# One list of steps for each of three engines in place of one list for all

## The chip, the cores and the metric

The kernel runs on one core of a Trainium2 chip. A core has four engines that matter here, each with an instruction queue of its own that it works off in order: TensorE (PE) multiplies matrices into the PSUM banks, VectorE (DVE) does elementwise work, scans and searches, ScalarE (ACT) evaluates functions, GpSimd (POOL) issues the gathers. They are kept in step by semaphores alone: an instruction waits until a counter has reached a value, and everything behind it on its engine waits too. The metric is the device time of one execution in microseconds, the median of several.

## The reference, cut to what matters

64 images, each with a text of 77 tokens, are embedded and sent through a small network. For one image:

```python
h = concat([patches @ W + b,                 # 36 image tokens of width 64
            text(x_txt)])                    # 77 text tokens: embedding, a decaying memory (scan),
                                             # layernorm, 4 layers of layernorm - W1 - gelu - W2
n = layernorm(h)                             # 113 tokens
h = h + mamba_forward_and_backward(n)        # conv, silu, softplus(dt), 16 states per channel:
                                             # state = exp(dt * A) * state + dt * B * x;  y = sum(state * C)
n = layernorm(h)
q = n @ Wq                                   # 8 heads
rows, w = product_keys(n)                    # top 16 of 64 twice, top 16 of their sums, softmax: per head
k, v = sum over 16 of w * table[rows]        # 32,768 rows of 128 numbers, keys and values side by side
out = h + causal_softmax(q k) v @ Wo
```

## The kernel before, in words

Nothing is tiled over images: each is worked off whole, and the work is pipelined over images. One pass over the pipeline is called a turn. In turn n seven stages run beside each other, each a Python generator that emits its instructions step by step:

- T, the text of image n+2 (17 steps, lines 457, 889, 1093): T0 tokens, embedding and `u`; T1 the memory scan; T2 `xt`; T3 centre and variance; T4 the normalized text; then three steps for each of four layers, T5 to T16: centre and variance (T5, T8, T11, T14), `hn`, hidden matmul, gelu and output matmul (T6, T9, T12, T15), the new `xt` and the next mean (T7, T10, T13, T16). T16 on TensorE is the `stream`: patches and head of the text.
- M, the mamba of image n+1 (15 steps, lines 508, 914, 1147): M0 mean, M1 centre and variance, M2 `xz`, M3 conv, M4 silu and on TensorE `dt_pre` and `bc`, M5 the split of `bc` and `dt`, M6 and M7 the state rows (a `b` multiply and a scan per group of four states, eight groups), M8 and M9 the `c` multiplies and the sum over the states, M10 `y` and `merged`, M11 and M12 the second layernorm, M13 `n2` and on TensorE the similarities `sims`, M14 the `heads` (q).
- K, the keys of image n+1 (15 steps, lines 622, 981, 1252), nearly all on VectorE: K0 to K4 the top 16 of each half and their places, K5 to K9 the candidates and their top 16, K10 ranks, K11 and K12 the chosen places (`found`), K13 weights; then on TensorE the `lend` sum and two transposes (also called K13), and on VectorE K14: `rows` (what GpSimd gathers by) and `spread`.
- D, one head's sum over the whole table for image n (12 steps, lines 760, 998, 1270): D0 to D3 on VectorE make `counts`; D3 on TensorE transposes them, D4 to D11 run two of 16 units each, in which TensorE fills a row bank and VectorE multiplies twice.
- L, the gathered sums of image n (12 steps, line 1301): L0 begins with the 32 matmuls of `dense_sum`; then each step multiplies half a chunk of gathered tiles, chunks c0 to c5 (99 tiles in eight chunks: 14, 14, 14, 14, 11, 11, 11, 10). H is the same for chunks c6 and c7 of image n-1 (4 steps). On ScalarE, L7 and H3 copy the sums (`low`, `high`).
- A, the attention of image n-1 (4 steps, lines 817, 1036, 1336): `sim`, masked softmax and `vw`, transposes, output.

GpSimd follows no list: for each image it waits for `rows`, and issues 99 indirect DMAs (line 426), each chunk when the sums of the image before have freed it.

`turn` (line 344) makes the generators, walks through the string `TURN` (line 105), and for each letter takes the next step of that stage. VectorE, ScalarE and TensorE each walk through the same string; a step in which an engine has nothing to do is an empty `yield`. The loop (line 372) holds two turns, 30 times, with four turns ahead of it and three behind. Two waits tie one turn to the next: M0 on TensorE waits for `spread` (line 1162), and GpSimd for `rows` (line 419). `Signal` (line 78) counts the steps of one semaphore, and asserts that they are issued in the order of its list.

Of the kernel before, what the change touches and what calls it, by code (L numbers as in the profile page):

```python
# [17 lines left out]
T = NI + NT  # L18
# [10 lines left out]
H = 8  # L29
# [90 lines left out]
def fused_embed_kernel(nc, x, tokens, wide_d, slim_d, table, out):  # L120
    with ExitStack() as ctx:
# [114 lines left out]
        wexp = sb("wexp", [T, H, TOP])  # L236
# [38 lines left out]
        def decay_cols(g):  # L275
# [43 lines left out]
                       + [f"decay_{d}{g}" for d in "fb" for g in range(NS // NG)]  # L319
                       + ["square2", "log2", "rstd2"])  # L320
        mix_p = signal("mix_p", ["mean", "var", "xz", "dt_pre", "bc"]
                       + ["b_f0", "b_f1", "b_f2", "b_f3", "b_b0", "b_b1", "b_b2", "b_b3"]
                       + ["c_f0", "c_f1", "c_f2", "c_f3", "c_b0", "c_b1", "c_b2", "c_b3"]
                       + ["y", "merged", "mean2", "var2"])
        key_p = signal("key_p", ["sims0", "sims1", "heads", "lend", "rows_turn", "wts_turn"])
        key_a = signal("key_a", ["heads", "wexp", "lend"])
        den_v = signal("den_v", ["own_sims", "top_less", "e1n", "hi", "rest", "mid", "last", "lo", "same_rank", "count",
# [15 lines left out]

        def turn(stages, n, i):

# [13 lines left out]
            if not isinstance(n, int) or n >= 1:  # L359
                running["H"] = sums_high(*last)  # L360
                running["A"] = attend(*last)
            for name in TURN.split():
                if name in running:
                    next(running[name])
            for steps in running.values():
                assert next(steps, "done") == "done"

        def schedule(eng, *stages):

            for n in range(-2, 2):  # L370
                turn(stages, n, n // 2)
            with eng.Fori(1, B // 2 - 1) as i:
                turn(stages, LoopTurn(i * 2, 0), i)
                turn(stages, LoopTurn(i * 2 + 1, 1), i)
            for n in range(B - 2, B + 1):
                turn(stages, n, n // 2)

# [61 lines left out]
        def _(v):  # L439
# [182 lines left out]
            def keys(b, p, k):  # L622

                groups = [(q, h) for q in range(2) for h in range(H)]
                for q in range(2):
                    v.wait_ge(*key_p.at(b, f"sims{q}"))
                    v.nop(nofuse=True)
                    ins = v.tensor_copy(own_sims[:, q, :], sims[q][:, RH, :])
                    if q == 1:
                        ins.then_inc(*den_v.of("own_sims"))  # L630
                    for h in range(H):
                        ins = v.max(topv[:, q, h, 0:8], sims[q][:, h, :])
# [184 lines left out]
            def attend(b, p, k):  # L817
# [22 lines left out]
                yield  # L840

            schedule(v, text, mix, keys, dense, sums_low, sums_high, attend)

        @block.scalar
        def _(a):
# [67 lines left out]
            def mix(b, p, k):  # L914
# [55 lines left out]
                yield  # L970
                a.wait_ge(*key_p.at(b, "heads"))
                if not first(b, 2):
                    a.wait_ge(*att_p.at(b - 2, "sim"))
                for c in range(2):
                    ins = a.activation(qT[:, p, 4 * c:4 * c + 4, :],
                                       (mix_bank, wide_bank)[c][0:64, 0:4 * T].rearrange("d (h t) -> d h t", h=4),
                                       ACT.Copy, scale=float(E) ** -0.5)
                ins.then_inc(*key_a.of("heads"))
                yield
# [84 lines left out]
        def _(t):  # L1064
# [82 lines left out]
            def mix(b, p, k):  # L1147
# [301 lines left out]
```

## Time and profile before

| | |
|---|---|
| median of 3 runs | 9447.3 us (9442.2 to 9455.17) |
| the profiled execution, its own time | 9445.08 us |
| its span | 9443.1 us |
| PE, PEld, DVE, ACT, POOL busy | 72%, 64%, 69%, 28%, 64% of the span |
| granted clock of TensorE, mean | 0.646 of full speed |

The span runs from the first instruction to the last of the profiled execution. A busy share is a mean over all stages of a turn; what an engine waits for shows in the idle time before an instruction, in brackets at the end of a timeline's row, with the instruction whose semaphore came last.
### The profile page before, as it was taken

What the parts mean: (1) busy time and instruction counts of PE and PEld (TensorE: products, weight loads), DVE (VectorE), ACT (ScalarE), POOL (GpSimd) and SP (SyncE); (2) the same over time, 40 slices, a digit from 0 to 9 for tenths busy, and PEclk for the clock granted to TensorE, in tenths of its full rate; (3) what the DMA queues carried; (4) which work ended last, traced back from release to release, by engine and by line L of the source; (5) the groups of instructions that cost most, each with busy time, mean ns of one, the idle gap of its engine ahead of it and who ended that gap; (6) DMA issues with size and microseconds to landing.
All of it is one profiled execution on the core that took longest, in us unless ns stands there. A gap on an engine that the chain in (4) does not pass through costs nothing.

```text
span 9443.1 us, 143221 instructions
## 1 busy us (share of the span) xinstructions
PE 6764.1 (72%) x42008; PEld 6022.9 (64%) x42008; DVE 6539.3 (69%) x22984; ACT 2631.8 (28%) x7114; POOL 6014.1 (64%) x6344
## 2 busy tenths in 40 slices
PE   4777777767777777677777776777777767777775
PEld 3666666666666666666666666666666666666665
DVE  5767767776677677776776776767767767676674
ACT  3222222222222222222222222222232222222320
POOL 2666666666666666666666666666666666666666
PEclk7656656666666666666666665666666666666666
DMA  1111111111111111111111111111111111111111
GB/s 41 48 49 45 48 48 46 49 46 46 50 46 46 49 46 50 46 46 49 46 46 50 46 49 45 46 50 46 45 50 46 50 46 46 49 46 45 51 44 48
DMA packets 233706, 444.10 MB, mean 47 GB/s; under 512 B 118976, under 2 KB 131264, under 8 KB 232640
## 3 DMA queue, kind: packets, MB, share of 16 engines
q0 software_dynamic: 202752, 415.64, 16.0%
q1 hardware_dynamic: 22784, 16.10, 0.8%
q8 instruction: 409, 6.70, 0.3%
q14 instruction: 465, 3.81, 0.1%
q10 hardware_dynamic: 7296, 1.85, 0.1%
HBM read 431.33 MB, written 1.85 MB: 46 GB/s over the span
## 4 chain that ended last, share of the span: by engine, by line
PE 39%; DVE 34%; issue 16%; ACT 7%; POOL 2%; DVEq 1%; DMA 0%; ACTq 0%; POOLq 0%; SPq 0%
PE head_bank L1068 14%; PE row_bank L1068 7%; PE text_bank L1068 6%; PE wide_bank L1068 6%; DVE state L564 5%; PE mix_bank L1068 3%; DVE state L726 3%; DVE state L722 3%; DVE dense_w L803 2%; POOL G L426 2%; ACT L905 2%; ACT hid L905 2%; PE hidden_bank L1068 2%; DVE state L789 1%; DVE pos L693 1%
## 5 line engine op out<-in xcount | busy, mean ns | idle before, releaser
L426 POOL DMA_INDIRECT G<-table,rows x6336 | 6004.5, 948 | 3385.0 <-issue 1903.2
L1068 PE MATMUL head_bank<-spread,G 128*128 128x128 f32 x12672 | 1838.2, 308 | 45.9 <-DMA G<-table,rows 45.9
L1068 PEld LDWEIGHTS head_bank<-spread,G 128*128 128x128 f32 x12672 | 1754.1, 223 | 58.9 <-issue 58.9
L803 DVE SCALAR_TENSOR_TENSOR dense_w<-row_bank,e1T 128x226 f32<-128x226 f32 x1024 | 398.6, 389 | 666.5 <-PE row_bank L1068 666.3
L1068 PE MATMUL row_bank<-bc_parts,own_row 128*128 128x113 bf16 x4096 | 535.4, 295 | 419.6 <-DVE state L574 394.0
L1068 PEld LDWEIGHTS row_bank<-bc_parts,own_row 128*128 128x128 bf16 x4096 | 375.8, 138 | 564.9 <-DVE state L574 486.1
L590 DVE TENSOR_TENSOR state<-state,row_bank 128x452 f32<-128x452 f32 x512 | 302.1, 621 | 583.9 <-PE row_bank L1068 583.9
L1068 PE MATMUL text_bank<-hid,wide 128*128 128x77 f32 x2048 | 455.1, 392 | 312.6 <-ACT hid L905 312.6
L1068 PEld LDWEIGHTS text_bank<-hid,wide 128*128 128x128 f32 x2048 | 405.5, 294 | 363.3 <-ACT hid L905 363.1
L1068 PE MATMUL hidden_bank<-hn,wide 128*128 128x77 f32 x2048 | 440.6, 385 | 244.1 <-DVE hn L500 244.1
L1068 PEld LDWEIGHTS hidden_bank<-hn,wide 128*128 128x128 f32 x2048 | 408.8, 296 | 281.7 <-DVE hn L500 264.7
L1068 PE MATMUL head_bank<-dense_w,dense_tab 128*128 128x113 f32 x4096 | 581.6, 313 | 0.4 <-issue 0.4
L1068 PEld LDWEIGHTS head_bank<-dense_w,dense_tab 128*128 128x128 f32 x4096 | 570.3, 228 | 18.0 <-issue 18.0
L1068 PE MATMUL row_bank<-countsT,pick_key 128*128 128x113 bf16 x2048 | 411.4, 276 | 122.0 <-DVE dense_w L807 120.2
L1068 PE MATMUL text_bank<-sq,wide 128*128 128x77 f32 x640 | 172.2, 360 | 450.1 <-ACT sq L859 450.1
L1068 PEld LDWEIGHTS text_bank<-sq,wide 128*128 128x128 f32 x640 | 123.6, 242 | 504.5 <-ACT sq L859 453.6
L859 ACT ACTIVATE sq<-cen 128x77 f32<-128x77 f32 x320 | 83.9, 262 | 1268.1 <-DVE cen L494 1264.5
L807 DVE TENSOR_TENSOR dense_w<-dense_w,row_bank 128x226 f32<-128x226 f32 x1024 | 400.0, 391 | 36.4
L1068 PE MATMUL row_bank<-partsT,pick_row 128*128 128x113 bf16 x2048 | 421.9, 281 | 0.0
L905 ACT ACTIVATE hid<-hidden_bank,wide 128x77 f32<-128x77 f32 x1024 | 248.1, 326 | 612.1 <-PE hidden_bank L1068 610.6
L960 ACT ACTIVATE mix_bank<-dt,a_neg 128x112 f32<-128x112 f32 x1024 | 303.7, 344 | 393.6 <-DVE wide_bank L552 331.4
L1068 PEld LDWEIGHTS row_bank<-countsT,pick_key 128*128 128x128 bf16 x2048 | 299.1, 150 | 174.5 <-issue 172.8
(230 smaller groups left out, 13578.3 us busy)
## 6 DMA issues: line engine op xcount, KB each, us to landing
G<-table,rows POOLq DMA_INDIRECT x6336, 2.5
xin<-patches SPq DMA_DIRECT2D x64, 108.0 KB, 2.3
wide<-wide_w SPq DMA_DIRECT2D x1, 3761.0 KB, 13.0
tok_i<-tokens SPq DMA_DIRECT2D x64, 38.5 KB, 3.2
dense_tab<-table SPq DMA_DIRECT2D x2, 1024.0 KB, 21.4
fused<-res ACTq DMA_DIRECT2D x64, 28.2 KB
slim<-slim_w SPq DMA_DIRECT2D x1, 528.5 KB, 15.1
```

Of the source, the lines that this page charges most:

```text
L426: g.indirect_dma_start(out=G[:, j, :], out_offset=None, in_=table, in_offset=bass.IndirectOffsetOnAxis(ap=rows[:, p, t:t + 1], axis=0)).th ...
L564: v.tensor_tensor_scan(h_ap, decay_bank[g % 2][:, 0:NG * T], h_ap, 0.0, ALU.mult, ALU.add).then_inc(*mix_v.of(f"scan_{d}{g}"))
L590: v.tensor_tensor(hg, hg, cb, ALU.mult).then_inc(*mix_v.of(f"c_{d}{g}"))
L693: ins = v.max_index(pos[:, h, 8:16], best[:, h, 8:16], cleft[:, h, :])
L722: v.tensor_tensor(hit[:, :, :], fa[:, q, 0:GP].unsqueeze(2).to_broadcast([T, GP, TOP]), W('iota16')[0:T].unsqueeze(1).to_broadcast([T, GP, ...
L726: v.tensor_tensor(hit4, hit4, topf[:, q, 0:RH, :].unsqueeze(2).to_broadcast([T, RH, TOP, TOP]), ALU.mult).then_inc(*key_v.of(f"pick{q}"))
L789: v.tensor_tensor(same_key, same_key, rank_w.unsqueeze(2).to_broadcast([T, 2, NK, TOP]), ALU.mult).then_inc(*den_v.of("ranked"))
L803: v.scalar_tensor_tensor(out=part, in0=both[:, 0], scalar=float(TOP), in1=e1T[:, :].unsqueeze(1).to_broadcast([128, UNIT, T]), op0=ALU.is_ ...
L807: v.tensor_tensor(part, part, both[:, 1], ALU.mult).then_inc(*den_v.of(f"w{u}"))
L905: ins = a.activation(hid[:, c, :], hidden_bank[:, c * NT:(c + 1) * NT], ACT.Gelu, bias=col('b1', i * FC + c))
L960: ins = a.activation(decay_of(g)[:, n, 1:T], dt[:, r, 1:T], ACT.Exp, scale=a_neg[:, c:c + 1])
L1068: return t.matmul(o, lhsT, rhs, start=start, stop=stop)
```

## The change: three lists

`TURN` is replaced by `TURN_V`, `TURN_A` and `TURN_P`, and `turn` and `schedule` take the list as an argument. The number of steps of each stage stays, and so does every instruction. Within a stage the order stays as well. Three steps of the M stage (`sims0`, `sims1`, `heads`) move from the counters of K to those of M, since a list may now have M14 behind K9 on one engine.

```diff
-TURN = """M T D M D T M D H D M T D H D D M T D H D T D H D D A M T A M M A T M M A T M T M M T M M
+TURN_V = """D T M D H L H A D D T M D M L D L T D D D M T D H D M T A T M L D T H M A M M
...
+TURN_A = """K T H T D T D H D M H D M M A K M H T M T K A L T D D M M T D K M T M A K M M
...
+TURN_P = """K H D H T K D D D M T D M D K M D T D D H D H D T K M K A M T A D T M M T M A
...
-                       + ["square2", "log2", "rstd2"])
+                       + ["square2", "log2", "rstd2", "heads"])
...
-                       + ["y", "merged", "mean2", "var2"])
-        key_p = signal("key_p", ["sims0", "sims1", "heads", "lend", "rows_turn", "wts_turn"])
-        key_a = signal("key_a", ["heads", "wexp", "lend"])
+                       + ["y", "merged", "mean2", "var2", "sims0", "sims1", "heads"])
+        key_p = signal("key_p", ["lend", "rows_turn", "wts_turn"])
+        key_a = signal("key_a", ["wexp", "lend"])
...
-        def turn(stages, n, i):
+        def turn(order, stages, n, i):
...
-            for name in TURN.split():
+            for name in order.split():
...
-        def schedule(eng, *stages):
+        def schedule(eng, order, *stages):
...
-                    v.wait_ge(*key_p.at(b, f"sims{q}"))
+                    v.wait_ge(*mix_p.at(b, f"sims{q}"))
...
-            schedule(v, text, mix, keys, dense, sums_low, sums_high, attend)
+            schedule(v, TURN_V, text, mix, keys, dense, sums_low, sums_high, attend)
...
-                a.wait_ge(*key_p.at(b, "heads"))
+                a.wait_ge(*mix_p.at(b, "heads"))
...
-                ins.then_inc(*key_a.of("heads"))
+                ins.then_inc(*mix_a.of("heads"))
...
-                        ins.then_inc(*key_p.of(f"sims{c // 2}"))
+                        ins.then_inc(*mix_p.of(f"sims{c // 2}"))
...
-                ins.then_inc(*key_p.of("heads"))
+                ins.then_inc(*mix_p.of("heads"))
...
-                t.wait_ge(*key_a.at(b, "heads"))
+                t.wait_ge(*mix_a.at(b, "heads"))
```

Written out, with the empty steps left out, the lists are these (before, all engines; then each engine now):

```
before: M0 T0 D0 M1 D1 T1 M2 D2 H0 D3 M3 T2 D4 H1 D5 D6 M4 T3 D7 H2 D8 T4 D9 H3 D10 D11 A0 M5 T5 A1 M6 M7 A2 T6
        M8 M9 A3 T7 M10 T8 M11 M12 T9 M13 M14 L0 L1 T10 K0 K1 L2 K2 K3 K4 T11 L3 K5 L4 K6 K7 L5 T12 K8 L6 K9 L7
        K10 L8 T13 K11 L9 T14 L10 K12 L11 T15 K13 K14 T16  (at the end an engine takes only what it has of these)
DVE:    D0 T0 D1 D2 D3 T1 M1 D4 M2 D5 T2 D6 D7 D8 M3 T3 D9 D10 M4 T4 A1 T5 M5 D11 T6 M6 A2 M7 M8 T7 M9 M10 T8
        M11 M12 T9 M13 K0 K1 K2 K3 K4 T10 K5 K6 T11 K7 T12 K8 K9 T13 K10 T14 K11 T15 K12 K13 T16 K14
ACT:    T0 M0 D3 M1 M2 M3 H3 T3 M4 A1 T5 M5 M6 T6 M7 A2 T8 M12 T9 A3 T11 T12 K9 M14 T14 T15 K13 L7
PE:     H0 H1 T0 D3 M0 T1 D4 M1 D5 M2 D6 T2 D7 D8 H2 D9 H3 D10 T3 A0 M4 T4 A1 D11 T5 M5 M6 T6 M7 A2 M8 M9 T7 A3
        M10 T8 M11 M12 M13 T9 L0 T10 L1 T11 L2 T12 M14 T13 L3 T14 L4 L5 L6 L7 L8 T15 K13 T16 L9 L10 L11
```

TensorE, end of a turn and beginning of the next. Before: the stream (`xin`, `xt`), then the mean of M0 (`hT`), the embedding of T0 (`onehot`, `xe`), M1 (`msq`).

```order
L1266 MATMUL wide_bank<-wide,vals 128x113
L1068 MATMUL hidden_bank<-xin,wide 64x36 x6
L1068 MATMUL hidden_bank<-xt,wide 64x77
L1068 MATMUL mix_bank<-hT,slim 64x113
L1068 MATMUL text_bank<-onehot,slim 128x77
L1068 MATMUL text_bank<-xe,wide 128x77
L1068 MATMUL mix_bank<-msq,slim 64x113
```

The same place now (`spread,G` are gathered tiles, `e_parts`, `counts` and `e1n` the transposes of D3):

```order
L1072 MATMUL hidden_bank<-xin,wide 64x36 x6
L1072 MATMUL hidden_bank<-xt,wide 64x77
L1072 MATMUL head_bank<-spread,G 128x128 x25
L1072 MATMUL head_bank<-spread,G 128x120
L1072 MATMUL head_bank<-spread,G 128x112
L1072 MATMUL head_bank<-spread,G 128x104
L1072 MATMUL text_bank<-onehot,slim 128x77
L1072 MATMUL text_bank<-xe,wide 128x77
L1072 MATMUL row_bank<-ident_bf,e_parts 128x113 x2
L1285 MATMUL row_bank<-wide,counts 128x113
L1286 MATMUL row_bank<-wide,e1n 128x113
L1072 MATMUL mix_bank<-hT,slim 64x113
```

28 tiles stand between the stream and T0: L9, L10 and L11 of this turn (17), H0 and H1 of the next (11). M0 has moved behind T0 and behind D3.

TensorE, at the state rows. Before: the row groups of M5 to M7 (`own_row`), T6 (`hn`, `hid`), then M8 and M9 (`own_row`, `state`).

```order
L1068 MATMUL row_bank<-bc_parts,own_row 128x113 x8
L1068 MATMUL text_bank<-sq,wide 128x77
L1068 MATMUL row_bank<-bc_parts,own_row 128x113 x32
L1068 MATMUL hidden_bank<-hn,wide 128x77 x4
L1068 MATMUL text_bank<-hid,wide 128x77 x4
L1068 MATMUL row_bank<-bc_parts,own_row 128x113 x16
L1068 MATMUL wide_bank<-state,wide 128x113 x4
```

The same place now:

```order
L1072 MATMUL text_bank<-sq,wide 128x77
L1072 MATMUL row_bank<-bc_parts,own_row 128x113 x24
L1072 MATMUL hidden_bank<-hn,wide 128x77 x4
L1072 MATMUL text_bank<-hid,wide 128x77 x4
L1072 MATMUL row_bank<-bc_parts,own_row 128x113 x32
L1072 MATMUL wide_bank<-state,wide 128x113 x4
```

T6 has moved ahead of M7: before, 10 row groups (40 matmuls) stood ahead of it and 4 behind it before the states are summed, now 6 and 8.

VectorE, end of a turn. Before: K11 and K12 (`state`, `state`, `found`), then T15 (`sq`, `hn`) and K13.

```order
L729 TENSOR_REDUCE found<-state 113x112
L494 TENSOR_TENSOR cen<-xt,text_bank 128x77
L722 TENSOR_TENSOR state<-row_bank,wide 113x1792
L726 TENSOR_TENSOR state<-state,row_bank 113x1792
L729 TENSOR_REDUCE found<-state 113x112
L498 TENSOR_TENSOR sq<-cen,rstd 128x77
L500 TENSOR_SCALAR hn<-sq,wide 128x77
L733 SCALAR_TENSOR_TENSOR flat<-found 113x112
```

Now:

```order
L733 TENSOR_REDUCE found<-state 113x112
L502 TENSOR_TENSOR sq<-cen,rstd 128x77
L504 TENSOR_SCALAR hn<-sq,wide 128x77
L726 TENSOR_TENSOR state<-row_bank,wide 113x1792
L730 TENSOR_TENSOR state<-state,row_bank 113x1792
L733 TENSOR_REDUCE found<-state 113x112
L737 SCALAR_TENSOR_TENSOR flat<-found 113x112
```

T15 has moved ahead of K12, and T14 (`cen`) ahead of K11.

## Rows read from the trace of the kernel before

**Rows 1.** The page, busy time of each engine, share, instructions.

```profile
PE 6764.1 (72%) x42008; PEld 6022.9 (64%) x42008; DVE 6539.3 (69%) x22984; ACT 2631.8 (28%) x7114; POOL 6014.1 (64%) x6344
```

**Rows 2.** Waits: engine, line, awaited; us in total, times, longest.

```profile
POOL G L426 <- issue: 1903.2, 6245, 0.3
POOL G L426 <- DVE rows L751: 1473.3, 63, 160.1
DVE rows L751 <- PE mix_bank L1265: 468.1, 64, 7.4
```

**Rows 3.** Instructions by tile: `rows`, then the gathers `G`.

```profile
L751 DVE CAST rows<-mix_bank x64: 275/276/277, 184.8 to 9286.0; 128x113 int32<-128x113 f32 x64
L426 POOL DMA_INDIRECT G<-table,rows x6336: 938/944/1387, 186.0 to 9414.5; - x198
```

**Rows 4.** Four stretches of one turn: length, busy time by engine, clock, DMA.

```profile
4962.60:5005.40 42.80, 29.46 (x175) 25.12 (x174) 31.84 (x82) 11.05 (x37) 32.44 (x35) 0.58 0.21 55
5005.40:5040.30 34.90, 22.46 (x145) 19.75 (x144) 23.85 (x38) 13.37 (x36) 26.37 (x29) 0.56 0.19 53
5040.30:5054.60 14.30, 11.44 (x44) 8.82 (x45) 5.41 (x30) 5.44 (x13) 10.95 (x12) 0.59 0.22 58
5054.60:5104.60 50.00, 39.52 (x287) 37.82 (x285) 39.56 (x211) 11.23 (x26) 24.12 (x26) 0.81 0.13 35
```

**Rows 5.** Timeline of VectorE: start, duration, line, tiles, idle before and releaser.

```profile
4961.30 0.28 DVE L751 CAST rows<-mix_bank 128x113 int32<-128x113 f32 x1 [7.37 <-PE mix_bank L1265]
4961.51 1.10 DVE L755 TENSOR_TENSOR spread<-wide_bank,wide 128x904 f32<-128x904 f32 x1
...
4973.65 0.58 DVE L523 TENSOR_SCALAR pre<-xpad,wide 128x113 f32<-128x113 f32 x2
...
5005.42 1.16 DVE L574 TENSOR_TENSOR state<-dtx,row_bank 128x452 f32<-128x452 f32 x2
...
5030.24 1.16 DVE L590 TENSOR_TENSOR state<-state,row_bank 128x452 f32<-128x452 f32 x2 [6.27 <-PE row_bank L1068]
...
5045.18 0.27 DVE L618 TENSOR_TENSOR n2T<-mcen,mrstd 64x113 f32<-64x113 f32 x1 [1.33 <-ACT mrstd L863]
...
5068.83 0.24 DVE L494 TENSOR_TENSOR cen<-xt,text_bank 128x77 f32<-128x77 f32 x1 [2.12 <-PE text_bank L1068]
...
5096.93 0.28 DVE L743 TENSOR_TENSOR vals<-wexp,wrec 113x112 f32<-113x112 f32 x1
5104.58 0.28 DVE L751 CAST rows<-mix_bank 128x113 int32<-128x113 f32 x1 [7.38 <-PE mix_bank L1265]
...
5251.31 0.28 DVE L751 CAST rows<-mix_bank 128x113 int32<-128x113 f32 x1 [7.38 <-PE mix_bank L1265]
```

**Rows 6.** Timeline of PE, same columns: front, middle and end of the turn.

```profile
4964.07 0.60 PE L1068 MATMUL mix_bank<-hT,slim 64*64 64x113 f32 x2 [0.68 <-ACT hT L918]
...
4965.64 0.71 PE L1068 MATMUL text_bank<-xe,wide 128*128 128x77 f32 x2 [0.33 <-ACT xe L893]
...
5049.40 3.75 PE L1068 MATMUL row_bank<-wide,n2T 64*113 64x256 f32 x8
...
5096.03 1.99 PE L1068 MATMUL hidden_bank<-hn,wide 128*128 128x77 f32 x8 [3.77 <-DVE hn L500]
...
5100.86 2.79 PE L1068 MATMUL wide_bank<-vals,wide 113*113 113x32 f32 x14
...
5110.25 0.61 PE L1068 MATMUL mix_bank<-hT,slim 64*64 64x113 f32 x2 [3.58 <-issue]
```

**Rows 7.** PE in two stretches of gathered tiles alone: length, busy, clock, DMA.

```profile
4971.50:4974.10 2.60, 2.50 (x10) 0.50 0.21 58
5070.40:5075.30 4.90, 4.89 (x42) 1.00 0.21 54
```

**Rows 8.** PE in two stretches, all instructions: unbroken work, then the turn's end.

```profile
5049.40:5060.00 10.60, 10.60 (x42) 0.50 0.20 54
...
5091.00:5104.60 13.60, 8.39 (x39) 0.50 0.00 1
```

More of the change, by code:

```diff
@@ L99, in __init__ @@
         self.value, self.parity = value, parity
-TURN = """M T D M D T M D H D M T D H D D M T D H D T D H D D A M T A M M A T M M A T M T M M T M M
-          L L T K K L K K K T K L L K K L T K L L K L K T L K L T K L T K K T"""
+TURN_V = """D T M D H L H A D D T M D M L D L T D D D M T D H D M T A T M L D T H M A M M
+            T M A M L L T M L M T L M K K K L K K L M T L K K T K T K K T K T K L T K K T K"""
+TURN_A = """K T H T D T D H D M H D M M A K M H T M T K A L T D D M M T D K M T M A K M M
+            L T M L M T L L K K K K D A T T M T K K M T L T T K D D L K D K T D L K L L L L"""
+TURN_P = """K H D H T K D D D M T D M D K M D T D D H D H D T K M K A M T A D T M M T M A
+            M M T A M T K M M M K T L T L T L K T M T K K L T L L L L K K L K T K T L K L L"""
 def idle(steps):
@@ L366, in turn @@
                 assert next(steps, "done") == "done"
-        def schedule(eng, *stages):
+        def schedule(eng, order, *stages):
             for n in range(-2, 2):
-                turn(stages, n, n // 2)
+                turn(order, stages, n, n // 2)
             with eng.Fori(1, B // 2 - 1) as i:
-                turn(stages, LoopTurn(i * 2, 0), i)
-                turn(stages, LoopTurn(i * 2 + 1, 1), i)
+                turn(order, stages, LoopTurn(i * 2, 0), i)
+                turn(order, stages, LoopTurn(i * 2 + 1, 1), i)
             for n in range(B - 2, B + 1):
-                turn(stages, n, n // 2)
+                turn(order, stages, n, n // 2)
         def first(b, n=1):
@@ L1056, in attend @@
                 yield
-            schedule(a, text, mix, keys, dense, sums_low, sums_high, attend)
+            schedule(a, TURN_A, text, mix, keys, dense, sums_low, sums_high, attend)
             for p in range(2):
@@ L1364, in attend @@
                 yield
-            schedule(t, text, mix, keys, dense, sums_low, sums_high, attend)
+            schedule(t, TURN_P, text, mix, keys, dense, sums_low, sums_high, attend)
 def kernel(**inputs):
```

## The prediction

> **What bounds the kernel now.** I read the page first: no engine is full. PE is busy 72% of the span, VectorE 69%, GpSimd 64% [rows 1]. So the order of the work, and what each engine waits for, sets the time. The waits come next: GpSimd waits 1473.3 us in all for `rows`, and 1903.2 us go in steps of 0.3 between its own gathers; VectorE waits 468.1 us for the transpose ahead of `rows` [rows 2]. A gather takes 0.948 us (6004.5 us busy for 6336 of them by the page) and 0.30 us to the next, so an image takes 99 x 1.25 = 124 us on GpSimd. `rows` is written every (9286.0 - 184.8) / 63 = 144.5 us [rows 3]. GpSimd therefore has some 20 us to spare in each turn and bounds nothing.
>
> What does bound is a chain that closes on itself. M0 waits for `spread`, and M0 to M14 and K0 to K14 of an image all stand in one turn, each step handing over to the next between PE, ScalarE and VectorE. The period of a turn is the time from one `rows` to the next: 143.3 us (4961.30 to 5104.58), and 146.7 us (to 5251.31) where the loop's back edge lies between [rows 5]. There PE's M0 stands 3.58 us idle with no releaser shown [rows 6]. I take the edge as unchanged, since each engine jumps once per two turns in both kernels.
>
> I cut the turn without an edge at four events, from the end of `spread` (4962.6) on. Leg A, 42.8 us, to the first `b` multiply of M6 (5005.4); leg B, 34.9, to the end of M9's reduction (5040.3); leg C, 14.3, to the end of K0 (5054.6); leg D, 50.0 + 1.3 for `rows` and `spread` [rows 4, 5]. VectorE is busy 31.8, 23.9, 5.4 and 39.6 us of them [rows 4], so no leg is at its floor, and what counts is which wait of each leg goes.
>
> **The change, leg by leg.** No instruction is added or taken away, and durations stay. The moved signals cost nothing: as many waits and increments as before, on other counters. What lies off this path is ScalarE (28% busy); its L7 copy now stands behind K13, where nothing waits for it until the attention of the next turn.
>
> Leg B. PE's T6 stood between M7 and M8: hidden matmul, gelu on ScalarE, output matmul. VectorE's third `c` multiply stood idle 6.27 us for it [rows 5]. Now T6 stands ahead of M7, while VectorE has the last scan of M6 (1.1), the softmax's end A2 (2.3) and the first `b` multiplies and scans of M7 left, some 6.8 us that need no new row group from PE, against some 5.2 us that T6 takes. The wait goes, but T7's add (0.3) and half-clock matmuls at the end give some back: -5.5. Bounds: -6.5 (all of the wait and the 0.2 behind it) and 0 (the next `b` row groups come as late as the `c` row groups did).
>
> Leg C. `n2` ends at 5045.45 [rows 5], but the similarities start at 5049.40 [rows 6]: T9 stands ahead of them on PE. Now M13 comes first: -3.9, with 0.2 back for a `mean2` behind one more PE step: -3.7. Bounds -4.0 and 0. T9 then delays nothing: `x1` (T10) is wanted by VectorE only after K4, some 12 us later.
>
> Leg D. Two waits stand in it: 2.12 us before T11 and 7.38 us before `rows` [rows 5]. The second arises as VectorE does K12 (6.04 us of three instructions of about 2 us) before T15's `hn`, so that T15's matmuls on PE start at 5096.03, take until 5100.86, and only then comes K13's `lend`; from there to `rows` it is 3.7 us (5104.58 - 5100.86) [rows 5, 6]. Now `hn` of T15 comes before K12, and T15's 4.8 us on PE lie under K12. What is left is `lend` and the transposes behind the weights: 3.7 of the 7.38 stay, 3.7 go. For T11 I count 1.0 of 2.12 left, since PE has the 32 matmuls of `dense_sum` and 7 tiles ahead of T10 in place of 14 tiles, but begins them later than before by T9's time. Sum: -4.8. Bounds -9.5 (both waits gone) and 0 (both return). PE can do it: between T14 and T15 it has 33 tiles, 7.5 us at 0.226 us a tile (4.74 us for 21 of them, from the first to the next instruction) [rows 7], under VectorE's K11 of 6 us and what is left of K10. A loss in legs B to D would need VectorE to wait for a step that now stands later on PE; those are T9 and M14 alone, and their results are wanted some 12 us later (`x1`) and only by K13's `lend` (the heads).
>
> Leg A is where the change may lose. L9 to L11, H0 and H1, 28 tiles, now stand on PE between the stream and T0, and M0 behind T0 and D3. Before, M0 starts 1.5 us after `spread` (4964.07) [rows 6]. Five tiles at the half clock (granted 0.50) took 2.34 us from their first to the next instruction, 0.468 each; at 1.00 it is 0.226 [rows 7]. The stream ends 0.8 us after `spread` as it does without an edge now. So the tiles end at 13.9 us at 1.2 GHz, at 7.1 us at 2.4 GHz. T0 adds 1.7 us (4964.61 to 4966.35, its first matmul following M0's at once) [rows 6], D3 another 0.7; M0 starts at 16.3 us at 1.2 GHz. VectorE in that time does D0, T0, D1, D2, D3: from the end of `spread` to the conv (4973.65) are 11.0 us [rows 5], less 1.3 for T16, M1, T1 and M2, so `counts` is there at 9.7 us. At 2.4 GHz that is the later one, and M0 starts at 10.3 us.
>
> What is given back: D1 to D3 no longer lie between M1 and the conv. From M0 to M6 it was 41.4 us (4964.07 to 5005.42). Laid out by steps with the same durations it is now, at 1.2 GHz: M0, M1, statistics and M2 on VectorE 4.1 us; D5 to D8, T2 and the wait for `xz` 6.9; conv 2.3; D9, D10 over the gate's three functions, and silu, 4.2; T3, `sim` and `dt_pre` on PE 6.1; the rest of the softmax's A1, ScalarE's dt functions and M5 3.5; D11 behind `vw` and T6 3.5. Sum 30.6, and 29.6 at 2.4 GHz. So leg A is 46.9 at one clock and 39.9 at the other, against 42.8: +4.1 or -2.9. I take 45.0, +2.2, nearer to the half clock: before, PE worked 10.6 us without a break at 0.50 (5049.4 to 5060), and the last 13.6 us of a turn, with waits in them, ran at 0.50 too [rows 8].
>
> The Trainium skill ("TensorE: Matmul & The Clock Gate", "What's actually happening") says the slow clock is the default and that activity lifts it. By that rule the moved block, which follows `lend` and the stream unbroken, would soon run at 2.4 GHz; that is rival 3.
>
> Hand-overs between engines that my layout has too short: +1.0. Sum: +2.2 - 5.5 - 3.7 - 4.8 + 1.0 = -10.8 us a turn. 63 periods give -680 us; the 184.8 us ahead of the first `rows` and the 157 us behind the last are taken as they are. The profiled execution's 9445.1 us less 680 are 8765; the median shown stands 2 us above that execution, so 8767 us.
>
> **The rivals.**
>
> 1. Slower: the 28 tiles are not covered. M0 starts at 16.3 us instead of 1.5, and M0 to M6 stays as long as it is, since PE's waits for VectorE (sim, `vw`, the units) take the place of D1 to D3. Leg A +14.9, the others -14.0 and +1.0: +1.9 a turn, 63 x 1.9 = +120, 9567 us. It decides from the point where M0 to M6 exceeds some 39.5 us. For it: a half clock at this place, and PE now does T3, `sim`, `dt_pre`, `vw` in a row. Against: 6.8 us of VectorE work have left this path for sure.
>
> 2. Half of it: leg D gives nothing, because PE, behind by T9 and the heads (now between T12 and T13), comes late to T13 to T15 and the wait before `rows` returns. +2.2 - 5.5 - 3.7 + 1.0 = -6.0, 9067 us. For it: leg D has the fullest PE (37.8 us of weight loads in 50) [rows 4].
>
> 3. PE at 2.4 GHz through the moved tiles. Leg A -2.9: -15.9 a turn, 8443 us. Against it: [rows 8].
>
> 4. GpSimd becomes the bound. A turn can't be shorter than 124 us: 63 x (144.5 - 124) = 1290 less, 8155 us. My turn is 132.5, so the other engines would have to be 8 us better than laid out. Gathers are early enough otherwise: chunk 5 is issued 97 us after `rows`, and L9 comes 130 us after.
>
> 5. No change, 9445 us: the waits go elsewhere and the closed chain keeps its length.
>
> **How the numbers follow.** Forecast 0.50, with a range of its own of 8600 to 8950 (leg A at either clock, legs B to D off by a quarter); rival 1: 0.10; 2: 0.17; 3: 0.14; 4: 0.05; 5: 0.04. Leaving out 1, 4 and 5 (0.19) and holding rivals 2 and 3, the range is 8420 to 9130. About 0.2% is what a measurement of this kernel can tell from no change. Faster 0.86, same 0.04, slower 0.10.
>
> **What the changed profile would show.** `rows` every 132 us or so without an edge, GpSimd's wait for it down from 20 to some 9 us a turn; no wait of 6 us before the `c` multiplies; similarities right behind `n2`; 3 to 4 us in place of 7.38 before `rows`; a block of 56 records of tiles at the head of the turn, whose clock tells between the forecast and rival 3. I am wrong if M6 starts later than 50 us after `spread`, if the wait before `rows` stays at 7 us, or if PE waits there for gathers.

## The result, and the profile after

The changed kernel takes 8177.5 us (median of 4 runs, 8176.35 to 8181.59) against 9446.7 us of the kernel before (median of 4, 9442.2 to 9455.17): a ratio of 0.8655, 95% interval 0.8641 to 0.8669. The prediction was 8767 us with a range of 8420 to 9130. The direction was right; the gain is almost twice the one predicted, and the time lies below the range, beside the rival that had been given a chance of 0.05, GpSimd as the bound (8155 us).

The profiled execution (8181.59 us, span 8179.8 us, mean granted clock 0.681) answers to [rows 1 to 3] so. First the page: each engine's busy time, share and instructions, then the chain that ended last, shares of the span by engine.

```profile
PE 6603.0 (81%) x42008; PEld 5911.4 (72%) x42008; DVE 6563.5 (80%) x22984; ACT 2629.7 (32%) x7114; POOL 6057.3 (74%) x6344
...
POOL 63%; issue 22%; DVE 7%; PE 6%; ACT 1%; DMA 0%; POOLq 0%; DVEq 0%; SPq 0%; ACTq 0%
```

The page's busy shares point at PE and VectorE, but the chain runs on GpSimd. The waits say why (engine, line, awaited: us in total, times, longest; lines of this kernel are those of before + 4):

```profile
POOL G L430 <- issue: 1927.6, 6327, 0.3
PE head_bank L1072 <- DMA G<-table,rows: 257.7, 65, 11.9
DVE rows L755 <- PE mix_bank L1269: 200.5, 64, 3.8
DVE state L594 <- PE row_bank L1072: 150.9, 127, 1.6
POOL G L430 <- DVE rows L755: 148.2, 1, 148.2
```

GpSimd waits for `rows` once, at the very start, where before it waited 63 times [rows 2]. From then on it issues gathers without a break, and PE now waits for them, 257.7 us in all. The two groups by tile give the periods:

```profile
L430 POOL DMA_INDIRECT G<-table,rows x6336: 940/945/1918, 174.2 to 8151.0; - x198
L755 DVE CAST rows<-mix_bank x64: 275/277/278, 173.0 to 8005.9; 128x113 int32<-128x113 f32 x64
```

`rows` comes every (8005.9 - 173.0) / 63 = 124.3 us, before 144.5 [rows 3]: 20.1 less, times 63 = 1268 us. The stretch ahead of the first `rows` is 11.8 us shorter (173.0 for 184.8), the one behind the last 16.8 longer (173.9 for 157.1); together these are the 1263.3 us between the two spans. A gather to the next is (8151.0 - 174.2) / 6335 = 1.259 us, so 99 of them take 124.6 us. That is the period, but for the first turns, which are shorter (118.3 us from the first `rows` to the second): in them the gathers fall behind. By the trace an image's first gather starts 1.2 us after its `rows` at the start, and 19 to 25 us after it from the eleventh image on. The busy share of POOL, 74%, does not show it, since the 0.3 us from one gather to the next are not counted as busy.

The four legs of a turn without a loop edge, cut as in [rows 4] (length, busy time by engine, clock, DMA):

```profile
4269.80:4308.80 39.00, 35.35 (x222) 31.55 (x220) 32.48 (x83) 10.85 (x35) 29.56 (x32) 0.63 0.22 57
4308.80:4336.40 27.60, 20.16 (x135) 17.36 (x133) 23.59 (x36) 13.19 (x38) 20.90 (x23) 0.57 0.21 53
4336.40:4346.70 10.30, 7.12 (x26) 4.90 (x26) 5.09 (x29) 3.10 (x7) 7.63 (x9) 0.63 0.19 51
4346.70:4391.10 44.40, 38.18 (x270) 36.49 (x269) 39.79 (x214) 13.85 (x32) 33.85 (x35) 0.81 0.21 54
```

Leg A takes 39.0 us where it took 42.8, B 27.6 for 34.9, C 10.3 for 14.3, D 44.4 + 1.3 for 50.0 + 1.3. VectorE's busy time is nearly the same in each (within 0.7 us); what went are waits. This turn of 122.6 us is one of the short ones: the 52 turns in the middle of the run take 124.7 us on the mean. VectorE's timeline at the events of [rows 5]:

```profile
4268.45 0.28 DVE L755 CAST rows<-mix_bank 128x113 int32<-128x113 f32 x1 [2.41 <-PE mix_bank L1269]
4268.66 1.10 DVE L759 TENSOR_TENSOR spread<-wide_bank,wide 128x904 f32<-128x904 f32 x1
...
4291.30 0.58 DVE L527 TENSOR_SCALAR pre<-xpad,wide 128x113 f32<-128x113 f32 x2
...
4297.28 0.62 DVE L539 TENSOR_TENSOR pre<-pre,gate 128x452 f32<-128x452 f32 x1
...
4308.76 1.15 DVE L578 TENSOR_TENSOR state<-dtx,row_bank 128x452 f32<-128x452 f32 x2
...
4325.09 2.44 DVE L594 TENSOR_TENSOR state<-state,row_bank 128x452 f32<-128x452 f32 x4
...
4341.24 0.27 DVE L622 TENSOR_TENSOR n2T<-mcen,mrstd 64x113 f32<-64x113 f32 x1 [1.28 <-ACT mrstd L867]
...
4391.08 0.28 DVE L755 CAST rows<-mix_bank 128x113 int32<-128x113 f32 x1 [3.71 <-PE mix_bank L1269]
```

The 6.27 us ahead of the `c` multiplies are gone (no bracket at 4325.09), and the 7.38 us ahead of `rows` are 3.71 here and 2.41 at the turn before. PE's timeline at the events of [rows 6]:

```profile
4270.17 6.03 PE L1072 MATMUL head_bank<-spread,G 128*128 128x128 f32 x34
4276.94 2.67 PE L1072 MATMUL head_bank<-spread,G 128*128 128x128 f32 x22 [0.74 <-DMA G<-table,rows]
...
4281.00 0.41 PE L1072 MATMUL mix_bank<-hT,slim 64*64 64x113 f32 x2
...
4341.57 3.75 PE L1072 MATMUL row_bank<-wide,n2T 64*113 64x256 f32 x8 [1.08 <-DVE n2T L622]
```

The 28 moved tiles are the first two rows (34 + 22 records), with a wait for a gather between them. M0's mean starts at 4281.00, 11.2 us after the end of `spread` in this turn, not 16.3. The similarities follow `n2` at once. The wait for a gather is where GpSimd holds up the other engines, and in most turns it is longer than here; two turns later:

```profile
4526.21 4.30 PE L1072 MATMUL head_bank<-spread,G 128*128 128x128 f32 x22 [4.37 <-DMA G<-table,rows]
```

What the clock did in the moved tiles (PE alone: stretch, length, busy, granted clock, DMA):

```profile
4269.70:4272.00 2.30, 2.30 (x13) 0.50 0.34 90
4272.00:4276.00 4.00, 4.00 (x28) 0.71 0.26 67
4276.00:4280.00 4.00, 3.24 (x26) 1.00 0.21 59
```

It rose from 0.50 to 1.00 inside the block. In [rows 8] it had stayed at 0.50 over 10.6 us of unbroken work, and on that the prediction's choice rested.

### The profile page after: what moved, and what is told of

Same layout as the page of the kernel before. It is cut to its first block, busy times and chain, and to the rows that moved or that the text cites. A ratio compares the mean times of both kernels' runs of the same rounds, so it can differ in the third digit from the quotient of the medians.

```text
span 8179.8 us, 143521 instructions
## 1 busy us (share of the span) xinstructions
PE 6603.0 (81%) x42008; PEld 5911.4 (72%) x42008; DVE 6563.5 (80%) x22984; ACT 2629.7 (32%) x7114; POOL 6057.3 (74%) x6344
## 4 chain that ended last, share of the span: by engine, by line
POOL 63%; issue 22%; DVE 7%; PE 6%; ACT 1%; DMA 0%; POOLq 0%; DVEq 0%; SPq 0%; ACTq 0%
POOL G L430 63%; PE head_bank L1072 2%; PE row_bank L1072 1%; PE wide_bank L1072 1%; PE text_bank L1072 1%; DVE state L568 1%; DVE dt L597 0%; PE mix_bank L1072 0%; PE hidden_bank L1072 0%; DVE state L730 0%; DVE dense_w L807 0%; DVE state L726 0%; DVE topi L656 0%; DVE topi L657 0%; DVE left L644 0%
## 5 line engine op out<-in xcount | busy, mean ns | idle before, releaser
L430 POOL DMA_INDIRECT G<-table,rows x6336 | 6047.7, 954 | 2078.2 <-issue 1927.6
L1072 PE MATMUL head_bank<-spread,G 128*128 128x128 f32 x12672 | 1954.1, 322 | 260.0 <-DMA G<-table,rows 257.7
L1072 PEld LDWEIGHTS head_bank<-spread,G 128*128 128x128 f32 x12672 | 1889.0, 238 | 282.3 <-issue 281.0
L1072 PE MATMUL text_bank<-hid,wide 128*128 128x77 f32 x2048 | 401.0, 357 | 349.8 <-ACT hid L909 349.8
L1072 PEld LDWEIGHTS text_bank<-hid,wide 128*128 128x128 f32 x2048 | 355.1, 261 | 396.8 <-ACT hid L909 396.5
L1072 PEld LDWEIGHTS head_bank<-dense_w,dense_tab 128*128 128x128 f32 x4096 | 602.9, 239 | 1.2 <-issue 1.2
L1072 PEld LDWEIGHTS row_bank<-countsT,pick_key 128*128 128x128 bf16 x2048 | 263.2, 136 | 208.4 <-issue 190.6
L1072 PEld LDWEIGHTS hidden_bank<-hn,wide 128*128 128x128 f32 x2048 | 358.0, 263 | 66.6 <-issue 42.4
L1072 PE MATMUL hidden_bank<-hn,wide 128*128 128x77 f32 x2048 | 390.9, 352 | 15.3 <-DVE hn L504 14.3
L1072 PE MATMUL wide_bank<-state,wide 128*128 128x113 f32 x2048 | 349.1, 330 | 0.0
```

Source lines behind the costliest of these rows:

```text
L430: g.indirect_dma_start(out=G[:, j, :], out_offset=None, in_=table, in_offset=bass.IndirectOffsetOnAxis(ap=rows[:, p, t:t + 1], axis=0)).th ...
L1072: return t.matmul(o, lhsT, rhs, start=start, stop=stop)
```

## Is GpSimd the bound? Three kernels

**Half of the gathers.** If GpSimd's 99 gathers set the turn, half of them must show the period that the other engines would reach.

```diff
-                    for j in range(STARTS[c], STARTS[c] + n):
+                    for j in range(STARTS[c], STARTS[c] + n, 2):
```

(The two waits on the count of gathers are lowered with it, and `G` is set to zero once. The kernel leaves out 48 of the 99 gathers of an image and so does not compute the reference; 51 stay, not 52 as the expectation has it.)

> The three lists, with every second gather left out (52 of 99 an image; the tiles that aren't gathered hold zeros, and TensorE multiplies them as before). Theory 1: GpSimd's gathers bound the changed kernel, and VectorE, ScalarE and TensorE alone would be faster: the time falls below 8177 us, to what their chain needs, some 7850 to 8050 us (TensorE waits 257.7 us for gathers in all, some 110 of them in the 64 turns' middle). Theory 2: the closed chain of the three engines sets the time and GpSimd only just keeps up: within 0.5% of 8177 us.

Measured: 7986.95 us (7973.04 to 7998.37, 4 runs), ratio to before 0.8451 (0.8437 to 0.8465).

```profile
POOL G L433 <- DVE rows L758: 3429.1, 57, 146.3
...
L758 DVE CAST rows<-mix_bank x64: 275/276/278, 181.7 to 7893.1; 128x113 int32<-128x113 f32 x64
```

GpSimd waits for `rows` again (57 times, and PE no longer for a gather), and the period is (7893.1 - 181.7) / 63 = 122.4 us. So PE, VectorE and ScalarE by themselves, with half of the gathers' traffic beside them, do a turn in 122.4 us, 1.9 under the 124.3 that they are held to; 63 x 1.9 is 122 us of the 190 that this kernel saves. The stretch behind the last `rows` gives 77 us (half of the last image's gathers), and the first `rows` comes 9 us later.

**The same of the kernel before**, to see that the cap is new and that fewer transfers do not by themselves speed up the other engines:

> One list for all engines, with every second gather left out as in the run beside it. Both theories: GpSimd has 20 us to spare in each turn, so 9447 us within 0.3%. Theory 3, the transfers themselves slow the other engines: clearly faster, by 1% or more.

Measured: 9396.65 us (9392.33 to 9404.53, 4 runs), ratio 0.9948 (0.9931 to 0.9965).

```profile
L758 DVE CAST rows<-mix_bank x64: 275/276/277, 193.4 to 9292.1; 128x113 int32<-128x113 f32 x64
```

The period is (9292.1 - 193.4) / 63 = 144.4 us, against 144.5: gathers bound nothing in the kernel before, as the prediction had read. The 50 us come behind the last `rows` (98.7 us for 157.1, less 8.6 at the start).

**More work on GpSimd.** Three memsets of a scratch tile behind each chunk, each behind a semaphore of the one before:

```diff
+                    for m in range(3):
...
+                        g.memset(scratch[:, :], 0.0).then_inc(*fill.of(f"s{c}{m}"))
```

> The three lists, all 99 gathers, and after each of the eight chunks three memsets on GpSimd, one after another (24 an image, on a tile that nobody reads). Theory 1 (GpSimd bounds): the time grows by 64 times what the memsets add to a turn of GpSimd, in full; at 0.3 us each 64 x 7.2 = 460 us, 8640 us. Theory 2 (the other engines bound): growth by less than half of what is added.

Measured: 8915.05 us (8912.01 to 8915.9, 4 runs), ratio to before 0.9435 (0.9419 to 0.9451). That is 737 us above the changed kernel, 11.5 us for each of 64 images, or 0.48 us for each of 24 memsets (the 0.3 us of the expectation came from no row). On GpSimd they add 325.5 us of memsets, 121.6 us of idle time ahead of these, and 284 us more between gathers (2211.7 for 1927.6), 731 us in all: what is added shows in full. GpSimd's wait for `rows` stays a single one (first row; the second has the memsets: busy us, mean ns, idle us before):

```profile
POOL G L432 <- DVE rows L766: 147.9, 1, 147.9
...
L444 POOL MEMSET scratch<- 128x128 f32 x1536 | 325.5, 212 | 121.6
```

With more work it never waits for the other engines, and with less it does. The cap is shown from both sides. What is left above the engines' own period is 1.9 us a turn. No kernel that computes the same with fewer gathers was run.

## Where did the rest come from? The legs, one at a time

All of these start from the kernel before, with a piece of the new lists; 63 turns divide each difference, which is taken to the runs of the kernel before beside them (medians 9446.1 to 9455.8 us). The cuts below are of the lists written out without empty steps.

**Leg A, the front alone.** PE's, ScalarE's and VectorE's new order up to M5, the old behind it; L9 to L11 stand behind T16 so that 28 tiles are at the head.

```diff
-DVE: T0 D0 M1 D1 T1 M2 D2 D3 M3 ...
+DVE: D0 T0 D1 D2 D3 T1 M1 D4 M2 ...
-PE:  M0 T0 M1 T1 M2 H0 D3 T2 D4 H1 ...  T13 L9 L10 T14 L11 T15 K13 T16
+PE:  H0 H1 T0 D3 M0 T1 D4 M1 D5 M2 ...  T13 T14 T15 K13 T16 L9 L10 L11
```

> The old list but for its front: VectorE, ScalarE and TensorE take their steps up to M5 in the new order, and L9 to L11 stand behind T16 on TensorE; T6, M13 and the order of T13 to T16 on VectorE stay as before. It is leg A alone. As predicted (+2.2 us a turn): 9447 + 139 = 9586 us. As the changed trace reads (leg A 39.0 us in a turn against 42.8): -3.8 us a turn, 9447 - 240 = 9210 us. Rival 1 of the prediction: +14.9 us a turn, 10,390 us.

Measured: 9049.06 us (9033.32 to 9052.25, 4 runs), ratio 0.9573 (0.9557 to 0.9589): 397 us less, 6.3 a turn, where the prediction had 2.2 more. The head of a turn on PE, where `spread` ends at 4191.91:

```profile
4192.62 8.81 PE L1072 MATMUL head_bank<-spread,G 128*128 128x128 f32 x56
...
4202.81 0.41 PE L1072 MATMUL mix_bank<-hT,slim 64*64 64x113 f32 x2
```

The granted clock of PE in the block (stretch, length, busy, clock, DMA):

```profile
4194.60:4196.60 2.00, 2.00 (x11) 0.50 0.46 82
4196.60:4198.60 2.00, 2.00 (x16) 0.78 0.19 53
4198.60:4202.00 3.40, 3.20 (x28) 1.00 0.18 46
```

The 28 tiles take 8.81 us, 0.315 each, and M0 starts 10.9 us after `spread`. M6's first multiply follows at 4229.82, 27.0 us after M0. From one `rows` to M6 it is 39.2 us without an edge and 42.3 to 42.7 with one, before 44.2 and 47.7. That is some 5.2 of the 6.3 us; the rest lies behind M6, in leg B (33.5 us for 34.7, the mean of 52 turns).

**The front with 11 tiles in place of 28.** L9 to L11 stay in the old place, so only H0 and H1 are at the head.

> As front_alone (M0 behind T0 and D3 on TensorE, D1 to D3 ahead of M1 on VectorE), but L9 to L11 stay where they were before, so that 11 gathered tiles (H0, H1) stand at the head in place of 28. Theory, that `counts` (10.0 us after `spread` in front_alone) and not the tiles (end at 9.4 us, M0 at 10.9) sets M0: at most 0.9 us a turn less than front_alone's 9049 us, 8990 to 9060 us. Rival, that the head's unbroken block is what raises TensorE's clock and the shorter one does not: M0 as early, but the matmuls from M0 to M6 at the half clock, about 1 us more a turn: 9100 us or more.

Measured: 9124.87 us (9123.33 to 9125.69, 4 runs), ratio 0.9652 (0.9636 to 0.9668): 76 us more than with 28 tiles (69 when each is set against the runs of the kernel before beside it), some 1.1 to 1.2 a turn. That is the rival's time, but not quite for its reason. PE at the head of a turn, where `rows` is written at 4227.50, with three stretches (all engines): in the tiles, behind the wait, and from M0 to M6:

```profile
4229.52 4.67 PE L1072 MATMUL head_bank<-spread,G 128*128 128x128 f32 x22
...
4238.96 0.35 PE L1072 MATMUL row_bank<-ident_bf,e_parts 113*128 113x113 bf16 x2 [3.63 <-DVE counts L797]
...
4239.63 0.64 PE L1072 MATMUL mix_bank<-hT,slim 64*64 64x113 f32 x2
...
4231.00:4235.00 4.00, 3.67 (x20) 3.43 (x20) 3.80 (x7) 0.40 (x3) 2.90 (x4) 0.67 0.40 83
...
4239.00:4243.00 4.00, 3.77 (x22) 2.49 (x23) 2.11 (x8) 1.62 (x6) 3.09 (x4) 0.50 0.22 60
...
4239.60:4268.10 28.50, 26.63 (x154) 23.17 (x154) 21.74 (x62) 10.18 (x32) 21.49 (x24) 0.50 0.22 54
```

And from M0 to M6 in the front with 28 tiles:

```profile
4202.80:4229.80 27.00, 24.35 (x154) 21.24 (x154) 22.16 (x64) 10.25 (x32) 20.38 (x22) 0.59 0.21 53
```

M0 is no earlier: it waits 3.63 us for `counts`. So the 17 further tiles, which bring the block from 4.67 to 8.81 us, fill a wait and cost nothing there. The clock had begun to rise in the 11 tiles too (0.67), but behind the wait it is back at 0.50, and M0 to M6 takes 28.5 us and not 27.0.

**The 28 tiles alone**, with D1 to D3 left where they were:

```diff
-PE:  M0 T0 M1 T1 M2 H0 D3 T2 D4 H1 ...  T13 L9 L10 T14 L11 T15 K13 T16
+PE:  H0 H1 M0 T0 M1 T1 M2 D3 T2 D4 ...  T13 T14 T15 K13 T16 L9 L10 L11
```

> The kernel before with the 28 tiles alone moved to the head of TensorE's turn (L9 to L11 behind T16, H0 and H1 ahead of M0); D1 to D3 stay between M1 and the conv on VectorE. It prices the tiles by themselves. With the tiles at 0.315 us each, as front_alone shows them (8.81 us for 28, its clock rising from 0.50 to 1.00 on the way): M0 starts about 8.5 us later than before, of which H0 and H1 (11 tiles, up to 5.1 us) are given back behind M2: 9660 to 9980 us. At the half clock throughout, as the prediction had it (12.4 us later): 9910 to 10230 us. Rival, that VectorE has other work at that place and the tiles cost nothing: 9450 us.

Measured: 9809.42 us (9805.0 to 9814.52, 4 runs), ratio 1.0375 (1.0358 to 1.0393): 5.7 us a turn more, in the range for 0.315 us a tile and below that for the half clock. PE in the block, where the tiles begin at 4248.33:

```profile
4249.00:4253.00 4.00, 4.00 (x21) 0.50 0.43 100
4253.00:4255.00 2.00, 2.00 (x16) 0.79 0.16 39
4255.00:4257.00 2.00, 2.00 (x21) 1.00 0.25 66
```

The clock rises in the block in this kernel too. From M0 (4257.37) to M6 (4297.70) are 40.3 us, about as long as before (41.4). So the tiles cost what rival 1 of the prediction feared of them, if at a smaller price. What turns +5.7 into -6.3 is the rest of the front's order, in which M0 to M6 takes 27.0 us and not 40.3: D1 to D3 no longer lie in that stretch, and the units D4 to D8 lie ahead of the conv and no longer behind it. What each of these moves gives was not measured.

**Leg B, T6 alone**, ahead of M7 on PE and ScalarE and ahead of M6 on VectorE (where A2 also moves ahead of M7, as in the new list):

```diff
-PE:  ... A1 M6 M7 A2 T6 M8 M9 ...
+PE:  ... A1 M6 T6 M7 A2 M8 M9 ...
```

> The kernel before with one move alone: T6 stands ahead of M7 on TensorE and ScalarE, and ahead of M6 on VectorE (leg B). If each leg gives by itself what the trace of the changed kernel shows for it (27.7 us against 34.9, so 7.2 less a turn): 9447 - 63 x 7.2 = about 8990 us. If the prediction's 5.5 is right: about 9100 us. Rival, that the `b` row groups come late in place of the `c` row groups and the wait only changes its place: 9400 to 9450 us.

Measured: 9123.56 us (9115.01 to 9129.82, 4 runs), ratio 0.9647 (0.9631 to 0.9663): 332 us, 5.3 a turn, against 5.5 predicted. The wait of 6.27 us before the `c` multiplies is gone here as well; the longest left is 1.6:

```profile
DVE state L594 <- PE row_bank L1072: 156.8, 129, 1.6
```

But the 5.3 are a balance: leg B is 7.4 us shorter (27.3 for 34.7, the mean of 52 turns), and leg A 1.3 and leg D 0.5 longer.

**Leg C, the similarities first**, on PE alone:

```diff
-PE:  ... M11 M12 T9 M13 M14 ...
+PE:  ... M11 M12 M13 T9 M14 ...
```

> The kernel before with one move alone: M13's similarities stand ahead of T9 on TensorE (leg C). If the legs are independent: 4.0 less a turn by the changed kernel's trace, about 9195 us (3.7 by the prediction: 9214 us). Rival, that T9 is then late and T11 on VectorE waits for what was saved, with leg D longer by as much: 9400 to 9450 us.

Measured: 9599.15 us (9593.57 to 9602.48, 4 runs), ratio 1.0147 (1.013 to 1.0164): 1.5% slower, by 2.3 us a turn, which neither theory had. PE and VectorE there:

```profile
4392.41 3.75 PE L1072 MATMUL row_bank<-wide,n2T 64*113 64x256 f32 x8 [1.08 <-DVE n2T L622]
```

```profile
4401.17 0.30 DVE L508 SCALAR_TENSOR_TENSOR xt<-text_bank,wide,xt 128x77 f32<-128x77 f32 x1 [8.81 <-PE text_bank L1072]
4401.39 0.22 DVE L632 COPY e<-row_bank 113x64 f32<-113x64 f32 x1
```

The similarities do come right behind `n2`, but on VectorE T10's `xt` still stands ahead of K0 and waits 8.81 us for T9, which is now behind them (4.06 before). Two more kernels follow the gain on. The first also moves T10 behind K4 and T11 behind K6 on VectorE:

> The kernel of sims_first_alone with a second move: on VectorE, T10 stands behind K4 and T11 behind K6 (as in the changed kernel), so that K0 no longer stands behind the wait for T9's output matmul, which was 8.81 us in sims_first_alone (4.06 before). Theory, that leg C needs both moves: K0 starts about 3.9 us earlier than before, and the time is near 9455 - 63 x 3.7 = 9222 us. Rival, that TensorE's T9 in front of everything that follows is late for T11, and leg D takes it back: 9400 us or more.

Measured: 9422.15 us (9409.02 to 9428.59, 6 runs), ratio 0.9962 (0.995 to 0.9975): 31 us, 0.5 a turn. PE and VectorE again:

```profile
4324.81 1.71 PE L1072 MATMUL wide_bank<-n2T,slim 64*64 64x113 f32 x8
4326.46 9.83 PE L1072 MATMUL head_bank<-dense_w,dense_tab 128*128 128x113 f32 x64
4336.13 3.30 PE L1072 MATMUL head_bank<-spread,G 128*128 128x128 f32 x28
4339.27 0.34 PE L1072 MATMUL text_bank<-xt,wide 128*128 128x77 f32 x2
```

```profile
4339.65 0.24 DVE L498 TENSOR_TENSOR cen<-xt,text_bank 128x77 f32<-128x77 f32 x1 [4.54 <-PE text_bank L1072]
```

Now K0 is early, and T11's `cen` waits 4.54 us for T10's mean, which on PE stands behind M14, `dense_sum` and 14 tiles. The second kernel moves M14 behind T12 and L1 behind T10 as well, as the new lists have it:

```diff
-PE:  ... M11 M12 T9 M13 M14 L0 L1 T10 L2 T11 L3 L4 L5 T12 ...
+PE:  ... M11 M12 M13 T9 L0 T10 L1 T11 L2 L3 L4 L5 T12 M14 ...
```

> The kernel of sims_first_and_t10 with a third move: M14's matmuls (3.5 us at the half clock) stand behind T12 on TensorE and behind T12 on ScalarE, and L1 stands behind T10, as in the changed kernel. Theory, that what took leg C's gain back is T10's mean on TensorE, late behind M14, `dense_sum` and L0 and L1 (T11's `cen` on VectorE waited 4.54 us for it in sims_first_and_t10): without M14 and L1 ahead of it, 3.5 + 1.7 us, that wait goes nearly, and the turn is 3 to 4.5 us shorter than before: 9160 to 9260 us. Rival, that the wait comes back ahead of T12 or at the end of the turn, where T13 to T15 stand behind the sums: 9380 us or more.

Measured: 9206.5 us (9200.13 to 9219.4, 4 runs), ratio 0.9748 (0.9732 to 0.9765): 244 us, 3.9 a turn. The leg's 3.7 needs all three moves: of M13 on PE, of T10 and T11 on VectorE, and of M14 and L1, of which the prediction had M14's later place only as a possible delay.

**Leg D, the tail alone**, on VectorE only:

```diff
-DVE: ... K10 T13 K11 T14 K12 T15 K13 K14 T16
+DVE: ... T13 K10 T14 K11 T15 K12 K13 T16 K14
```

> The kernel before with one move alone, on VectorE only: T13, K10, T14, K11, T15, K12, K13, T16, K14 at the end of the turn (leg D). If the wait before `rows` falls from 7.4 to 3.7 us with nothing else moved: 9447 - 63 x 3.7 = about 9214 us; with the prediction's whole 4.8 about 9145 us; with the 5.6 of the changed kernel's trace about 9094 us. Rival, that T13 to T15 wait for TensorE, which still has the sums L8 to L11 between them, and the wait only moves ahead of T14 or T15: 9400 us or more.

Measured: 9250.71 us (9242.66 to 9260.76, 4 runs), ratio 0.9777 (0.976 to 0.9793): 205 us, 3.3 a turn. The wait before `rows` falls as predicted:

```profile
4428.83 0.28 DVE L755 CAST rows<-mix_bank 128x113 int32<-128x113 f32 x1 [3.71 <-PE mix_bank L1269]
```

**Legs B to D together**, the front left as before:

> The changed kernel's lists from A1 on (legs B, C and D), with the front of the turn as it was before (M0 first, the sums spread out). Theory, that the legs add up and only leg A was mis-sized: 16.8 less a turn by the changed kernel's trace of its legs (7.2 + 4.0 + 5.6), about 8390 us; by the prediction's terms 13 to 14 less, 8565 to 8630 us. With the 6.3 that the front alone gave, 16.8 would make 121.4 us a turn, next to the 122.4 measured with half of the gathers left out. Rival, that the legs do not add up (the front's gain is found a second time in the others, as one floor): 8250 us or less here.

Measured: 8573.39 us (8568.98 to 8578.74, 4 runs), ratio 0.9065 (0.905 to 0.9081): 882 us, 14.0 a turn.

```profile
POOL G L430 <- DVE rows L755: 546.5, 63, 154.5
```

GpSimd still waits for `rows` in every turn, so this kernel is not at the cap. The 16.8 us of the legs' cut in the changed kernel did not come, nor did the rival's 8250 us. Legs B to D are 15.9 us shorter here too, but with the old front leg A is 1.7 longer.

## Why the prediction was wrong

**The step that failed is leg A.** Its term was +2.2 a turn. The front alone gives -6.3, of which -5.3 lie in leg A itself, and leg A is 5.3 shorter in the changed kernel too where GpSimd does not hold it up. Each turn cut at the four events, the change of each leg against the kernel before (us, means of the 52 turns in the middle of each run, turns with and without an edge; the sums differ a little from the differences of whole times):

| | A | B | C | D | sum |
|---|---|---|---|---|---|
| predicted (with +1.0 for hand-overs) | +2.2 | -5.5 | -3.7 | -4.8 | -10.8 |
| front alone | -5.3 | -1.2 | +0.1 | +0.1 | -6.3 |
| T6 alone | +1.3 | -7.4 | +0.1 | +0.5 | -5.4 |
| legs B to D together | +1.7 | -7.4 | -3.8 | -4.7 | -14.2 |
| changed kernel, half of the gathers | -5.3 | -7.4 | -3.9 | -5.7 | -22.3 |
| changed kernel | -2.6 | -7.8 | -3.8 | -6.2 | -20.4 |

With half of the gathers the other engines are 11.5 us a turn better than predicted: 7.5 of it in leg A, 1.9 in leg B, 1.1 in legs C and D, and 1.0 in the hand-overs that I added and that did not appear. In the changed kernel GpSimd takes some of leg A back: with PE's wait for gathers, M0 starts 14.6 us after `spread` on the mean, and 11.6 with half of them. That the front alone and legs B to D together (-6.3 and -14.0, so 9446 - 63 x 20.3 = 8167 us) come so near to the measured 8177.5 is chance: with half of the gathers the two together give some 2 us more than their sum, and the cap takes as much away.

Two sizes were off in leg A. M0 was put at 16.3 us after `spread`, from 0.468 us a tile, and starts at 10.9 with the front alone: the clock rose inside the moved block (0.50, then 1.00), and the tiles took 0.315. The rows on which I chose the half clock came from other places of the turn; rival 3, with the clock at full speed, had M0 at 10.3 and was close. And M0 to M6 was laid out as 30.6 us, or 29.6 at full clock, and takes 27.0, or 28.5 at 0.50 (27.8 in the turn of the changed kernel above). The layout was too long, most of all at its end: from the end of the `pre` multiply with `gate` to M6 it had 6.1 + 3.5 + 3.5 = 13.1, and the changed kernel takes 4308.76 - 4297.90 = 10.9. Which of those steps run beside each other was not taken apart. So even the better bound, -2.9, was too high.

**Legs B to D: right in sum, by luck in part.** Together they measure -14.0, as predicted, but leg B's 7.4 lie beyond the bound of 6.5 that was given for it, and leg A's 1.7 with the old front made up for it. Leg C has its 3.7 (3.9 alone), leg D 4.7 of 4.8 (the tail alone gives 3.3 a turn, and its wait before `rows` falls by the 3.7 that were forecast). For leg C the prediction said that T9 behind the similarities delays nothing. That holds only since T10 stands behind K4 on VectorE and M14 behind T12 on PE; the first it knew, the second's 3.5 us it left out.

**The cap.** The prediction named the right bound and its condition: GpSimd decides if the other engines are 8 us better than laid out. They were, and the cap's price was right (8155 for 8177.5). The 8 us themselves set unlike things side by side: 132.5 is a turn without an edge (143.3 - 10.8), and 124 the mean over both kinds. By the mean the forecast was 144.5 - 10.8 = 133.7, some 9 above the cap, and the other engines came to 122.4. The chance of 0.05 took such a distance for an unlikely sum of errors, while leg A alone, chosen near its unfavourable end, was off by 7.5.

**Of the signs that were named**, four came: no wait ahead of the `c` multiplies, similarities right behind `n2`, 2.4 to 3.7 us before `rows`, and a block of 56 records whose clock tells the cases apart. Two did not: `rows` every 132 us, and some 9 us of GpSimd's wait a turn. One sign of being wrong was PE waiting for gathers at that block, and it does, at 4276.94 and 4526.21.

**Rival 1** (slower) has its mechanism shown, since the tiles alone cost 5.7 us a turn, but the rest of the front's order pays for it twice over. Rivals 2 and 5 are excluded by the tail and the legs above.

## What to carry to other kernels

Work out for every engine what it needs for one turn with nothing to wait for, issue gaps included, and treat the largest of these as the floor that a better order can reach; then weigh its chance by how many of your terms would have to err; where one term has most of the distance in it, the chance is not small. Compare means with means: a turn without a loop edge is not the period. And a term that agrees with its measured sum may still be wrong in its parts, so cut the measured turn at the same events as the predicted one. A step moved on one engine pays only with the steps that wait for it moved on the other engines: follow the gain to the next wait until it reaches the end of the turn. A price per instruction taken at one place need not carry to another: 0.468 us a tile at the half clock became 0.315 in the moved block.

## What was not expected of the hardware

The granted clock of TensorE rose from 0.50 to 1.00 within the block of 28 tiles in three kernels, while 10.6 us of unbroken work at another place of the turn had stayed at 0.50 [rows 8]. The gathers are slightly dearer in the changed kernel: 1.259 us from one to the next on the mean against some 1.25 (0.948 + 0.30), with a longest one of 1918 ns against 1387 [rows 3]. That they are issued without a break is not shown as the cause: with legs B to D alone, where GpSimd waits for `rows` in every turn, they are as dear (0.956 us busy, the longest 1890 ns). And a move of one step on one engine, which takes nothing away and adds nothing, cost 1.5%.
